# A two-layer token mixer on one core: layer 1 keys by one projection and DMA, scores in three runs, and norms moved beside the projections

### Which function is being tuned?

```python
# layer 0: the two classes of tokens
q_n = q_pure / jnp.linalg.norm(q_pure, axis=-1, keepdims=True)
sim = (qg_n[None, None] * q_n).sum(-1).mean(-1)
sim = (sim - sim.min()) / (sim.max() - sim.min())
pos = sim > 0.9
# layer 1: attention; k_rope is one for all heads, kv is both key and value
ckv = x @ Wkva
kv_latent, k_rope = (ckv[:, :, :R], ckv[:, :, R:])
kv = (kv_latent @ Wkvb).reshape(b, t, H, NOPE).transpose(0, 2, 1, 3)
q = jnp.concatenate([q_nope, _rope(q_rope)], axis=-1)
k = jnp.concatenate([kv, _rope(k_rope)], axis=-1)
v = jnp.concatenate([kv, jnp.zeros_like(k_rope)], axis=-1)
att = jnp.einsum('bhqd,bhkd->bhqk', q, k) / jnp.sqrt(jnp.float32(D))
att = jax.nn.softmax(jnp.where(mask, att, -jnp.inf), axis=-1)
y = jnp.einsum('bhqk,bhkd->bhqd', att, v)
return y.transpose(0, 2, 1, 3).reshape(b, t, H * D) @ Wo
```

### Which lines change?

In the similarity part, the square root, reciprocal, product and sum over heads are done for each block inside the projection stage, one block late. The 0/1 product that spreads the classes is in bf16. Of the four class_q writes, which ScalarE all did, it keeps two; VectorE and GpSimd take one each. The key DMAs of the first two layer 0 blocks are issued inside the projection stage.

In layer 1 attention, the latent keys and both rotary forms come from one projection (KX). VectorE rotates 32 rows, and 12 DMAs spread the rows over the partitions; two products with a constant and a separate latent projection go. The weights of the softmax are turned back on TensorE and moved by ScalarE instead of turned by VectorE; the weighted sum takes one product of 128 rows per sequence instead of 16 small ones. The scores of a step are issued in three runs, with turns, the output projection and the input projections between them; the output projection shares the two banks of the input projections. The sum of x and y goes into this stage on GpSimd, block by block. The tables and weights are ordered to fit, which is left out below.

The similarity part:

```diff
+        def spread_keys(sp, blk, heads=range(H0)):
+            for h in heads:
+                row8 = slice(D0 * h, D0 * h + D0)
+                sp.dma_start(k_x[row8, blk % 2, :, h % (2 * HPG), :],
+                             k_f[row8, blk * BLK:(blk + 1) * BLK].rearrange("p (s k) -> p s k", k=S)).then_inc(d_kx[blk % 2], 16)
...
+                    if blk == 3:
+                        sp.wait_ge(d_zero, 1)
+                        sp.wait_ge(c_kfc, 1)
+                        spread_keys(sp, 0, range(0, 5))
+                    if blk == 4:
+                        spread_keys(sp, 0, range(5, 11))
+                    if blk == 5:
+                        spread_keys(sp, 0, range(11, H0))
+                    if blk == 6:
+                        sp.wait_ge(c_kfc, 2)
+                        spread_keys(sp, 1, range(0, 8))
+                    if blk == 7:
+                        spread_keys(sp, 1, range(8, H0))
...
+                def root(blk):
+                    norms = lie[:, 1, groups_in(blk), :]
+                    act.wait_ge(c_red, 2 * blk + 2)
+                    act.activation(norms, norms, ACT.Sqrt).then_inc(c_root, 1)
+
...
+                def cosines(blk):
+                    dots, norms = lie[:, 0, groups_in(blk), :], lie[:, 1, groups_in(blk), :]
+                    v.wait_ge(c_root, blk + 1)
+                    v.reciprocal(norms, norms).then_inc(c_inv, 1)
+                    v.wait_ge(c_inv, blk + 1)
+                    v.tensor_tensor(dots, dots, norms, ALU.mult).then_inc(c_cos, 1)
+                    v.wait_ge(c_cos, blk + 1)
+                    v.tensor_reduce(alike[:, groups_in(blk)], dots, AX_X, ALU.add)
 
...
-            def _(sp):
-                for blk in range(2):
-                    spread_keys(sp, blk)
...
+            def _(eng):
+                s = 3
+                pool.wait_ge(n_class, 1)
+                pool.tensor_scalar(class_q[:, :, S * s:S * (s + 1)], own_class[:], c("class_not")[:, s:s + 1],
+                                   c("class_own")[:, s:s + 1], ALU.mult, ALU.add)
 
...
             def _(eng):
-                act.activation(norm[:], lie[:, 1], ACT.Sqrt).then_inc(n_root, 1)
+                act.activation(class_seq[:], c("class_seq"), ACT.Copy).then_inc(n_seq, 1)
                 act.wait_ge(n_class, 1)
-                for s in range(SEQ):
+                for s in range(2):
                     act.activation(class_q[:, :, S * s:S * (s + 1)], own_class[:], ACT.Identity, bias=c("class_own")[:, s:s + 1],
                                    scale=c("class_not")[:, s:s + 1])
...
                 pe.matmul(e_ps[:], ones[0:2, :], small[:, 2:4], start=True, stop=True).then_inc(n_pe, 1)
+                pe.wait_ge(n_seq, 1)
                 pe.wait_ge(n_spread, 1)
                 for n in range(2):
-                    ins_ = pe.matmul(key_ps[:, n * BLK:(n + 1) * BLK], c("class_seq"),
+                    ins_ = pe.matmul(key_ps[:, n * BLK:(n + 1) * BLK], class_seq[:],
                                      spread[:, n * 16:(n + 1) * 16, :], start=True, stop=True)
...
-                v.wait_ge(n_root, 1)
-                done(v.reciprocal(inv[:], norm[:]))
-                done(v.tensor_tensor(inv[:], inv[:], lie[:, 0], ALU.mult))
-                done(v.tensor_reduce(sim[:, 0, :], inv[:], AX_X, ALU.add))
-                done(v.tensor_scalar(sim[:, 0, :], sim[:, 0, :], 1.0 / H0, None, ALU.mult))
+                done(v.tensor_scalar(sim[:, 0, :], alike[:], 1.0 / H0, None, ALU.mult))
...
                 v.wait_ge(n_class, 1)
+                v.tensor_scalar(class_q[:, :, 2 * S:3 * S], own_class[:], c("class_not")[:, 2:3], c("class_own")[:, 2:3],
+                                ALU.mult, ALU.add)
                 v.tensor_tensor(class_k[:], own_class[:], over_g(c("far_key")), ALU.mult)
```

Layer 1 attention, TensorE and the DMAs:

```diff
+            def keys_in(eng, blk):
+                eng.wait_ge(f_keys[blk % 2], 16 * KEY_DMAS * (blk // 2 + 1))
+
+            @block.sync
+            def _(sp):
+                for blk in range(NBLK):
+                    half = blk % 2
+                    lat, turned, crossed = k_l[:, half, :], k_r[:, half, 0, :], k_r[:, half, 1, :]
+                    after(sp, f_lt, blk - 1)
+                    sp.wait_ge(f_kl, blk + 1)
+                    sp.dma_start(lat[0:HALF, :], lat[HALF:P, :]).then_inc(f_keys[half], 16)
+                    sp.wait_ge(f_kr, blk + 1)
+                    after(sp, f_scored, SPB2 * (blk - 1))
+                    for m in range(4):
+                        at = ROPE * m
+                        if m:
+                            sp.dma_start(turned[at:at + ROPE, :], turned[0:ROPE, :]).then_inc(f_keys[half], 16)
+                        sp.dma_start(crossed[at:at + R, :], turned[R:ROPE, :]).then_inc(f_keys[half], 16)
+                        sp.dma_start(crossed[at + R:at + ROPE, :], turned[0:R, :]).then_inc(f_keys[half], 16)
 
...
                 def project_in(blk, part):
                     if part == 0:
                         after(pe, f_ql, 4 * blk - 2)
-                        pe.matmul(bank(K4)[:], wk[:], tokens(blk), start=True, stop=True).then_inc(f_k4, 1)
+                        pe.matmul(bank(KX)[:], w_kx[:], tokens(blk), start=True, stop=True).then_inc(f_kx, 1)
                         after(pe, f_ql, 4 * blk)
                         rope(blk, 0, ROPE0)
                     if part == 1:
+                        pe.wait_ge(f_turn, 2 * blk + 1)
+                        after(pe, f_added, 2 * (blk - 3) + 1)
+                        rope(blk, 1, ROPE1)
                         pe.wait_ge(f_kt, blk + 1)
-                        pe.wait_ge(f_turn, 2 * blk + 1)
-                        for m in range(2):
-                            rows64 = slice(64 * m, 64 * m + 64)
-                            pe.matmul(bank(SEL0 + m)[:], c("spread")[rows64, :], k_tmp[rows64, :],
-                                      start=True, stop=True).then_inc(f_sel, 1)
-                        pe.wait_ge(f_kr, 2 * blk + 1)
-                        pe.matmul(bank(KL)[:], w_kl[:], tokens(blk), start=True, stop=True).then_inc(f_klm, 1)
+                        pe.wait_ge(f_kl, blk + 1)
+                        after(pe, f_added, 2 * (blk - 3) + 2)
+                        rope(blk, 2, ROPE2)
                     if part == 2:
-                        pe.wait_ge(f_kr, 2 * blk + 2)
-                        rope(blk, 1, ROPE1)
-                        pe.wait_ge(f_kl, blk + 1)
-                        rope(blk, 2, ROPE2)
-                    if part == 3:
                         pe.wait_ge(f_raw, 2 * blk + 1)
...
+                def score_cos(n):
                     blk, half = n // SPB2, n // SPB2 % 2
                     if n % SPB2 == 0:
                         pe.wait_ge(f_turn, 2 * blk + 2)
                         pe.wait_ge(f_qp, 2 * blk + 2)
-                        pe.wait_ge(f_ql, 4 * blk + 4)
-                        pe.wait_ge(f_kr, 2 * blk + 2)
-                        pe.wait_ge(f_kl, blk + 1)
+                        keys_in(pe, blk)
                     after(pe, f_turned, n)
...
+                def score_sin(n):
+                    half = n // SPB2 % 2
+                    for part, tok, seq, dst in tiles(n):
...
+                def score_latent(n):
+                    blk, half = n // SPB2, n // SPB2 % 2
+                    if n % SPB2 == 0:
+                        pe.wait_ge(f_ql, 4 * blk + 4)
+                    for part, tok, seq, dst in tiles(n):
                         ins_ = pe.matmul(dst, k_l[part, half, tok], q_l[part, half, seq], start=False, stop=True,
                                          skip_group_check=True)
                     ins_.then_inc(f_scored, 1)
...
+                def turn_back(n, gg):
+                    pe.wait_ge(f_scaled, n + 1)
+                    after(pe, f_moved, PAIR * n + gg)
+                    chunks = rows[:, n % 3, :].rearrange("p (m g c) -> p m g c", m=4, g=PAIR)
+                    for m in range(4):
+                        ins_ = pe.transpose(t_ps[:, m * P:(m + 1) * P], chunks[:, m, gg, :], ident)
+                    ins_.then_inc(f_back, 1)
+
...
                 def weigh(n):
+                    blk = n // SPB2
                     if n % SPB2 == 0:
-                        pe.wait_ge(f_lv, n // SPB2 + 1)
-                    pe.wait_ge(f_back, n + 1)
+                        pe.wait_ge(f_lv, blk + 1)
+                    pe.wait_ge(f_moved, PAIR * (n + 1))
                     after(pe, f_kept, n)
                     for gg in range(PAIR):
-                        g = n % SPB2 * PAIR + gg
                         for s in range(SEQ):
-                            for a in range(2):
-                                for m in range(4):
-                                    heads = prob[:, n % 2, m, gg].rearrange("p (j a) q -> p j a q", a=2)[:, :, a, :]
-                                    ins_ = pe.matmul(o_ps[32 * m:32 * m + 32, gg * SEQ + s],
```

(172 more changed lines are left out.)

100 lines of the change are left out of this document (43 added, 57 removed).

### Where does the old version spend its time?

One profiled execution on the slowest core, in us unless ns is written; L12 is line 12 of the kernel. 1 busy time (PEld: TensorE's weight loads), 2 busy tenths in 40 slices (PEclk: granted clock), 3 DMA queues, 4 the chain that ended last, 5 costly groups with the idle time before them and its releaser, 6 DMA issues. The chain is left out here.

```text
span 652.3 us, 21199 instructions
## 1 busy us (share of the span) xinstructions
PE 506.2 (78%) x9067; PEld 290.8 (45%) x9067; DVE 411.3 (63%) x659; ACT 249.8 (38%) x447; POOL 187.8 (29%) x184
## 2 busy tenths in 40 slices
PE   4677952678998579677988878878576629999996
PEld 2175631345655467433545545545441223444442
DVE  4364783498999357636655656655526576777765
ACT  2434422366777354245343434434123411222221
POOL 2007000153453234136645635636333000000000
PEclk9957995798999757899999999999885959999999
DMA  5702101011110012000000000000000000001001
GB/s 177 171 2 81 49 6 22 12 24 26 25 26 8 5 55 57 15 3 2 4 4 3 5 4 3 5 4 4 4 2 0 0 2 0 16 18 33 17 16 34
DMA packets 41454, 15.37 MB, mean 24 GB/s; under 512 B 22001, under 2 KB 41090, under 8 KB 41362
## 3 DMA queue, kind: packets, MB, share of 16 engines
q1 hardware_dynamic: 40114, 12.51, 8.5%
q10 hardware_dynamic: 1248, 1.51, 0.7%
HBM read 7.79 MB, written 2.10 MB: 15 GB/s over the span
## 5 line engine op out<-in xcount | busy, mean ns | idle before, releaser
L1286 POOL TENSOR_TENSOR f_rows<-f_rows,f_stat 128x1024 f32<-128x1024 f32 x32 | 61.2, 1913 | 70.5 <-DVE f_stat L1338 36.2
L862 POOL TENSOR_TENSOR d_rows<-d_rows,d_stat 128x1024 f32<-128x1024 f32 (+1 forms) x24 | 39.0, 1624 | 56.6 <-DVE d_stat L922 56.5
L1638 ACT ACTIVATE tanh<-g_ps 128x512 f32<-128x512 f32 x36 | 21.5, 597 | 77.6 <-PE g_ps L1600 68.2
L1213 PE MATMUL f_o_ps<-f_prob,lat_v 128*32 128x64 f32 x2048 | 35.9, 227 | 8.5 <-issue 7.6
L1213 PEld LDWEIGHTS f_o_ps<-f_prob,lat_v 128*32 128x32 f32 x2048 | 32.1, 115 | 20.8 <-issue 20.8
L1343 DVE STREAM_TRANSPOSE f_rows<-f_s_ps 128x1024 f32<-128x1024 f32 x16 | 20.0, 1250 | 33.6 <-PE f_s_ps L1198 33.6
L1651 DVE SCALAR_TENSOR_TENSOR gated<-tanh,g_ps 128x512 f32<-128x512 f32 x36 | 24.7, 687 | 25.3 <-ACT tanh L1638 25.3
L1136 PE MATMUL q_ps<-yn_f,wq_rope 128*128 128x512 f32 x64 | 33.3, 620 | 1.3 <-ACT k_l L1259 1.3
L928 DVE TENSOR_REDUCE d_stat<-d_s_ps 128x32 f32<-128x1024 f32 (+1 forms) x24 | 25.0, 1042 | 14.8 <-PE d_s_ps L792 14.8
L1600 PE MATMUL g_ps<-yn_f,wg 128*128 128x512 f32 x64 | 33.2, 600 | 1.3 <-PEq L1454 1.3
L1622 PE MATMUL dn_ps<-hidden,wd 128*128 128x512 f32 x64 | 33.2, 600 | 1.1 <-DVE hidden L1664 1.1
(11 more groups left out here) (270 smaller groups left out, 1154.6 us busy)
## 6 DMA issues: line engine op xcount, KB each, us to landing
k_f<-in_x_dram SPq DMA_DIRECT2D x8, 256.0 KB, 3.1
x_st<-in_x_dram SPq DMA_DIRECT2D x8, 256.0 KB, 2.8
k_x<-k_f SPq DMA_DIRECT2D x128, 16.0 KB
out_dram<-total_t SPq DMA_DIRECT2D x8, 256.0 KB, 2.3
w_st<-w_subj_t SPq DMA_DIRECT2D x31, 64.0 KB, 1.8
con<-shape_constants_dram ACTq DMA_DIRECT2D x1, 797.0 KB, 7.3
wq<-in_L_ffn_Wq_dram ACTq DMA_DIRECT2D x1, 512.0 KB, 6.0
w_subj<-in_L_cond_weight_dram SPq DMA_DIRECT2D x1, 512.0 KB, 4.7
```

The costliest lines, as they stand in the source:

```text
L862: pool.tensor_tensor(by_key(n), by_key(n), per_head(n, 2), ALU.mult).then_inc(d_scaled, 1)
L1213: ins_ = pe.matmul(o_ps[32 * m:32 * m + 32, gg * SEQ + s], lat_v[:, n // SPB2 % 3, g, s, 2 * a:2 * a + 2], heads, start=(a == 0), stop=(a ...
L1286: return pool.tensor_tensor(r, r, stat[:, n % 3, which, :].unsqueeze(2).to_broadcast([P, PAIR * H1, S]), op)
```

### How fast was the old version?

| what | us |
| --- | --- |
| time, median of 3 | 650.91 |
| profiled execution, its own time | 654.04 |
| its span | 652.3 |
| PE busy | 506.2 (78%) |
| DVE busy | 411.3 (63%) |
| ACT busy | 249.8 (38%) |
| POOL busy | 187.8 (29%) |
| 383 to 407 us (layer 1 attention), 24.00 us: PE, DVE, ACT, POOL busy | 19.68, 14.76, 9.56, 10.74 |
| 407 to 428 us (the same), 21.00 us: PE, DVE, ACT, POOL busy | 19.01, 13.54, 9.54, 12.65 |
| granted TensorE clock in those two stretches | 1.00 |
| 90 to 110 us (similarity), 20.00 us: PE, DVE busy | 4.90, 12.98 |

### Faster or slower?

New time over old: 0.9577, so faster.

The kernel after takes 623.68 us (median of four, 620.49 to 627.45), against 651.36 us (650.67 to 652.12, now four runs) for the kernel before: a ratio of 0.9577, 95% interval 0.952 to 0.9634.

The account below looks back on a forecast made before the run. Layer 1 attention was taken to go at TensorE's pace, the similarity stage as one chain. From 650.9 us: minus 18 for eight blocks, plus 4 for the first DMA chain, minus 9 for similarity, giving 628 us, range 613 to 642.

Parts of the forecast that it names:

- A shorter list and spread scores give back about as much as the new wait costs: Layer 1 attention: shorter lists and scores spread between other work regain idle time about equal to a wait of 1.8 us a block.
- Most of the 2.86 us for two products with a constant and the latent projection is gained: Layer 1 attention, TensorE's list for a block: removing these products gains most of 2.86 us.
- Eight turns and eight products cost what the old sum did: Layer 1 attention, each step: turns 1.09 us plus products 1 to 2 us, about equal to the old weighted sum's 1.99 us.
- The block: Layer 1 attention: a block takes 20.0 us instead of 22.3 us, so eight blocks save 18 us.
- The new wait, 1.8 us a block: Layer 1 attention: output projection shares banks that VectorE frees only behind a row turn, a wait of about 1.8 us a block.
- The first block's chain of 12 DMAs, 4 us: Layer 1 attention: the first block must wait for a chain of 12 DMAs, adding some 4 us.
- the slow case of the forecast: Layer 1 attention: each block's 12 DMAs take 2 us each, blocks about 25 us, 663 us in all; slower had chance 0.09.
- The similarity part, 9 us: Similarity stage, one chain: root, reciprocal and product save about 4.3 us, bf16 class product and halved class writes more; 9 us.
- the forecast's 1.3: Similarity stage: the class product in bf16 falls from 3.78 to about 1.3 us.
- the moved steps: Projection stage: it has just room for the similarity steps moved into it; no separate cost was given.

### Why was the prediction right?

The forecast was 628 us; 623.7 us were measured. The direction and the size hold. The stage that was named as the place (layer 1 attention, paced by TensorE) gave 19.5 us of the 29.4 us between the profiled runs, but for a reason that the forecast put second.

- **The main cause.** TensorE's list in layer 1 attention had runs of hundreds of small products, and the engine paused inside them, 26.1 us in 21 pauses with no engine to wait for, about every 128th product or a multiple of it. After the change 2.5 us are left. With nothing but the three score runs spread between the projections, all products as before, 7.9 us of pauses were left and the stage fell from 212.6 to 195.2 us, 17.4 of its 19.5 us in one profile of each kernel; blocks in the middle at full clock fell from 25.0 to 21.8 us, and to 21.3 with the whole change. By whole runs the order alone is worth 1.9% of the time, somewhat under half of the 4.2%. With the runs put together again in the new kernel the stage rose to 209.7 us: 14.4 us of pauses stood there, and a new wait of 11.0 us for a bank. The size of the step, 128 products with their weight loads, is that of one instruction load (253 records, that is instructions in the trace, to a load), and in the six traces (before, after, and four variants) 68 of 71 such pauses end 2.3 to 3.0 us after the start of an instruction load. So the reading is that short products use up the list faster than it is loaded, and long ones between them give it time. What is shown is the place of the pauses, their tie to the loads, and that the order takes most of them away; no run changed the loading alone.
- **"A shorter list and spread scores give back about as much as the new wait costs"** (1.8 us a block, 14 us in all): the mechanism was right, the term too small. 23.6 us of pauses went, against 8.7 us for the new wait.
- **"Most of the 2.86 us for two products with a constant and the latent projection is gained"**: this failed as the carrier of the sum. TensorE's busy time in the stage fell by 3.0 us in all, or by 9.8 us (172.2 to 162.4) in a run at a clock near that of before (0.96 against 0.98), that is 1.2 us a block. With this work gone and the scores spread, but the old sum of 64 small products a step kept, 22.2 us of pauses stood in the stage, against 7.9 in the old kernel with the order alone changed, and the stage was no shorter than with the whole change. This fits that taking long products out of the list lets the short ones pause more often; other things differ between the two kernels as well.
- **"Eight turns and eight products cost what the old sum did"**: 21.9 us of turns and 19.2 us of products stand against 35.9 us, 5.2 us more, part of it by the lower clock.
- **The block.** Forecast was 20.0 us, counted down from one block of 22.3 us; a block in the middle takes 21.1 us. The saving still came out, because 22.3 us was a good block: two of before took 25.7 and 27.2 us. The very interval that it was read from became no shorter (22.8 us, at a clock of 0.93 instead of 1.00). One interval had been read where seven were in the trace, and it was luck that the two errors met.
- **The new wait, 1.8 us a block**: right in size, 1.74 us a time, but in five of the eight blocks, 8.7 us and not 14. With the sum added ahead of the row turn the kernel took 613.2 us, 10.5 us less; a part of that is a better clock, and runs at nearly the same clock differ by 9.0 us.
- **The first block's chain of 12 DMAs, 4 us**: too large. The first two block starts lie 13.6 us apart instead of 12.8, at a granted clock of 0.57 instead of 1.00; with the sum added first and a clock of 0.86 there, 12.1. The issue of these DMAs takes about 0.6 us each, and a copy of 32 KB lands in 2.0 us, so the slow case of the forecast (2 us each, one after the other) was far off.
- **The similarity part, 9 us**: 7.1 us at the first score. The steps were right, 8.1 us together (root, reciprocal, product and sum 3.5 us less; class product 3.78 us of busy time to 1.01, where the forecast's 1.3 had no row behind it; the three engines' class writes end after 2.86 us instead of 4.63), and one more gain was missed: before, the next stage began 3.9 us after the last class write, and the last of the first 32 key copies that SyncE issued from 92.1 us on, at about 0.75 us each, ends at 116.0 us, just ahead of that start (116.8 us); after, with the copies issued earlier, the gap is 0.3 us. Two costs were missed as well. The wider output weights take 64 records instead of 32 (1.95 to 3.66 us), and the projections begin 2.9 us later. And the moved steps did not quite fit: the projections, to their last norm sum, take 40.3 us instead of 38.7, with a wait of 0.6 us for tokens queued behind key copies; a part of the rest is the clock of the first 10 us (0.74 instead of 0.80). No run took these steps of the similarity part one by one; they are read from the two traces.

The Trainium skill, "Trainium Architecture — The Big Picture", section "The software stack", says that instructions are 64 bytes and that the streams are put into each engine's memory when the program is loaded. The size agrees with the trace (0.72 MB for 11,137 records, 65 bytes each). If the sentence is read to mean that the whole stream lies there before the run, the trace does not agree: 44 loads run inside the stage. The Trainium skill's "Perfetto Trace Analysis", section "Optimization Strategy", reads gaps that repeat on the engine that should be saturated as a possible lack of buffers; here the order alone cut them from 26.1 to 7.9 us with the same buffers.

### What carries over to other kernels?

Before taking work out of an engine's list, add up the pauses that the profile puts down to nothing, and count the records between them: if the counts repeat inside runs of equal instructions, and instruction loads in the trace keep the same distance from the ends of the pauses, the list is too dense there, and spreading the runs between long instructions can be worth more than removing work. When two users share a bank, look at where the reader of the bank stands in its own list; here moving one add ahead of one turn was worth about 9 us at nearly the same clock. And take the period of a loop from all its rounds, not from one.

### What did the runs show of the hardware?

In the kernel before, TensorE paused for 0.2 to 2.1 us inside runs of independent products, 126 to 128 matmul records apart or a multiple of that, with 253 records to an instruction load. All 21 pauses ended 2.3 to 2.9 us after the start of a load, and the 44 loads of the stage started at least 3.3 us apart. Runs of 64 score products with projections between them hardly paused in the new kernel (2.5 us in 193 us), runs of 208 did in the old one (18.5 us in 212.6 us). Short runs alone were not enough: with the weighted sum of 64 small products a step put back into the new kernel, 22.2 us of pauses stood in 193.8 us.
